# Row sums of a transposed macro tile two units ahead, block transposes spread over four units

**Profiler page.** One profiled execution on the slowest core, in us unless ns is written; L12 is line 12 of the kernel. 1 busy time (PEld: TensorE's weight loads), 2 busy tenths in 40 slices (PEclk: granted clock), 3 DMA queues, 4 the chain that ended last, 5 costly groups with the idle time before them and its releaser, 6 DMA issues. The chain is left out here.

```text
span 2615.1 us, 33425 instructions
## 1 busy us (share of the span) xinstructions
PE 2574.4 (98%) x12792; PEld 2123.6 (81%) x12792; DVE 1591.8 (61%) x2312; ACT 763.1 (29%) x1132; POOL 864.6 (33%) x906
## 2 busy tenths in 40 slices
PE   7999999999999999999999999999999999999999
PEld 6888888888888887888788887888788878877887
DVE  6554445544554564564644645776877687676667
ACT  4333333333333231222212212222322332232222
POOL 1344344444444313323333233222222322222223
PEclk9999999999999999999999999999999999999999
DMA  4133333545444437768688687785577558645654
GB/s 167 65 128 118 130 131 112 129 120 137 120 117 128 121 141 274 253 223 322 224 293 277 220 316 228 270 269 193 193 279 259 191 193 289 243 166 221 233 197 137
DMA packets 286027, 511.95 MB, mean 196 GB/s; under 512 B 132944, under 2 KB 181200, under 8 KB 272080
## 3 DMA queue, kind: packets, MB, share of 16 engines
q1 hardware_dynamic: 285904, 510.35, 57.7%
HBM read 406.73 MB, written 103.55 MB: 195 GB/s over the span
## 5 line engine op out<-in xcount | busy, mean ns | idle before, releaser
L423 PE MATMUL ps<-XCh,WU 128*128 128x512 f32 x1512 | 592.0, 392 | 12.7 <-DVE p L1336 6.3
L424 PE MATMUL ps<-XCl,WU 128*128 128x512 f32 x1512 | 589.7, 390 | 0.0
L425 PE MATMUL ps<-XCh,WU 128*128 128x512 f32 x1512 | 589.4, 390 | 0.0
L738 POOL TENSOR_TENSOR hh<-C 128x512 f32<-128x512 f32 x108 | 150.6, 1395 | 824.9 <-ACT C L928 824.9
L729 POOL TENSOR_TENSOR UTl<-hh,UTh 128x512 fp32r<-128x512 f32 x216 | 285.9, 1346 | 320.2 <-ACT UTh L893 320.2
L423 PEld LDWEIGHTS ps<-XCh,WU 128*128 128x128 f32 x1512 | 284.5, 188 | 79.2 <-DVE p L1336 7.6
L423 PE MATMUL ps<-WD,UTh 128*128 128x512 f32 x864 | 338.4, 392 | 10.1 <-DVE res L1262 4.6
L424 PE MATMUL ps<-WD,UTh 128*128 128x512 f32 x864 | 337.0, 390 | 0.0
L425 PE MATMUL ps<-WD,UTl 128*128 128x512 f32 x864 | 336.9, 390 | 0.0
L425 PEld LDWEIGHTS ps<-XCh,WU 128*128 128x128 f32 x1512 | 284.6, 188 | 59.6
L424 PEld LDWEIGHTS ps<-XCl,WU 128*128 128x128 f32 x1512 | 284.6, 188 | 58.8
(11 more groups left out here) (143 smaller groups left out, 3758.0 us busy)
## 6 DMA issues: line engine op xcount, KB each, us to landing
WU<-wu_dram SPq DMA_DIRECT2D x108, 1792.0 KB, 7.3
WD<-wd_dram SPq DMA_DIRECT2D x216, 512.0 KB, 5.5
xT_dram<-stage SPq DMA_DIRECT2D x56, 256.0 KB, 4.3
stage<-xT_dram SPq DMA_DIRECT2D x56, 256.0 KB, 7.3
xt<-L_attn_hidden_states SPq DMA_DIRECT2D x32, 256.0 KB, 2.6
x_dram<-rc SPq DMA_DIRECT2D x32, 256.0 KB, 2.0
wu_dram<-stage SPq DMA_DIRECT2D x64, 128.0 KB, 2.2
wu_dram<-bl SPq DMA_DIRECT2D x64, 128.0 KB, 2.1
```

The lines of the kernel that those rows point to most:

```text
L423: pe.matmul(dst, lh, rh, start=start, stop=False, skip_group_check=True)
L424: pe.matmul(dst, lh, rl, start=False, stop=False, skip_group_check=True)
L425: return pe.matmul(dst, ll, rh, start=False, stop=stop, skip_group_check=True)
L738: pool.tensor_tensor(hh[:, s % 2, u, 1], C21[:], C22[:], ALU.mult).then_inc(hh2_ok, 1)
```

**Starting point.**

| quantity | value |
|---|---|
| time, median of 3 runs | 2620.3 us (2619.66 to 2621.29) |
| profiled execution, its own time | 2616.93 us |
| span of the profile | 2615.1 us |
| TensorE busy | 2574.4 us (98%) |
| VectorE busy | 1591.8 us (61%) |
| ScalarE busy | 763.1 us (29%) |
| GpSimd busy | 864.6 us (33%) |
| granted TensorE clock, mean | 0.998 |

**Reference program.**

```python
def _L0_attn_ref(hidden_states, ...):            # h: after retention and its output product
    residual = h + residual
    h = rmsnorm(residual, mlp_norm_w)
    gate, y = jnp.split(h @ gate_w, 2, axis=-1)  # 512 -> 2 x 1408
    return residual + gate * jax.nn.sigmoid(gate) * y @ down_w

def _L0_ffn_ref(x, w_gate, w_up, w_down):        # 512 -> 2048 -> 512
    h = silu(x @ w_gate) * (x @ w_up)
    return _sparsify_2to4(h) @ w_down

x = x + _L0_attn_ref(_layernorm(x), ...)
x = x + _L0_ffn_ref(_layernorm(x), ...)
```

**Patch.** A new buffer `sums` holds the four sums of row blocks of the next macro tile. They are made in units 8 and 9 of a macro tile, and no longer at its end in buffers that the units use too. The normalizing and block transposing of eight row blocks of 512 goes from two units of four blocks (3 and 7) to four units of two blocks (3 to 6), with the normalized rows in `sums` as the place between. Both halves are loaded in units 0 and 1, with statistics in units 1 and 2; the transposed rows are stored in units 4 and 6 and loaded back in unit 7, and these transfers are issued after the weight loads of their unit. The operands are then made by 7 roundings and 7 rests of 1024 elements each (before: 11 roundings, 11 rests and 8 sums of 512 or 1024). The first loads of down weights go from unit 1 to unit 3, the first residual loads from unit 1 to units 4 and 5. At the end of a macro tile, ScalarE's and GpSimd's work for the left-over down products changes its place among the other work; the waits of unit 0 that the shared buffers called for are gone. The compiler's scratch space for dynamic DMA is set to 512.

```diff
-STAT_UNITS, NORM_UNITS = (1, 5), (3, 7)
+LOAD_UNITS, STAT_UNITS, TURN_UNITS, STORE_UNITS, BACK_UNIT, SUMS_UNITS = (0, 1), (1, 2), (3, 4, 5, 6), (4, 6), 7, (8, 9)
+SCALAR_UNIT = 3
...
+        sums = sb(ctx, "sums", [P, 4, 2, TOK])
+        ordered = sums[:].rearrange("p a k t -> p (a k) t")
...
 # SyncE, unit n
                 if n == 1:
                     sp.wait_ge(x2_out, 16 * STEPS)
+                if n == 3:
                     for k in range(WD_SLOTS):
                         load_down(k)
-                    for half in range(2):
-                        load_res(0, half)
-                if macro < MACROS - 1:
-                    if f == 0:
-                        load_half(macro + 1, 0)
...
+                if n in (4, 5):
+                    load_res(0, n - 4)
...
                 for k in after:
                     load_down(k + WD_SLOTS)
+                if macro < MACROS - 1:
+                    if f in LOAD_UNITS:
+                        load_half(macro + 1, LOAD_UNITS.index(f))
+                    if f in STORE_UNITS:
+                        store_turned(macro + 1, STORE_UNITS.index(f))
+                    if f == BACK_UNIT:
+                        load_xT(macro + 1)
...
 # GpSimd, unit n
+                if macro >= 4:
+                    for k in early:
+                        rest(k)
                 hidden2(n)
-                if n + 1 in MACRO_FIRST and n + 1 < UNITS:
-                    for k in sum(downs_between(macro), []):
+                if macro < 4:
+                    for k in early:
                         rest(k)
+                for k in late:
+                    rest(k)
...
 # ScalarE, last unit of a macro tile
                 if last:
-                    early, late = downs_between(macro)
+                    if macro >= 4:
+                        for k in early:
+                            hidden_round(k)
                     turned_round(macro + 1, 0)
-                    for k in early:
-                        hidden_round(k)
+                    turned_round(macro + 1, 1)
                 act.wait_ge(sum_ok, 5 * n + 5)
                 act.activation(C21[:], C21[:], ACT.Silu).then_inc(sg2_ok, 1)
                 if last:
-                    for i in range(1, 3):
+                    waiting = late if macro >= 4 else early + late
+                    for i in range(2, 7):
                         turned_round(macro + 1, i)
-                    for k in late:
-                        hidden_round(k)
-                    for i in range(3, 11):
-                        turned_round(macro + 1, i)
+                        if i - 2 < len(waiting):
+                            hidden_round(waiting[i - 2])
...
 # VectorE
+            def row_sums(macro, part):
+                S = [by_block(sums[:, i]) for i in range(4)]
+                dve.wait_ge(xT_in, 128 * macro)
+                dve.wait_ge(turned, BSUB * macro)
+                if part == 0:
+                    dve.tensor_tensor(S[0], A22, A21, ALU.add).then_inc(sums_ok, 1)
+                    dve.wait_ge(sums_ok, made + 1)
+                    dve.tensor_tensor(S[1], S[0], A11, ALU.subtract).then_inc(sums_ok, 1)
+                else:
+                    dve.tensor_tensor(S[2], A11, A21, ALU.subtract).then_inc(sums_ok, 1)
+                    dve.wait_ge(sums_ok, made + 2)
+                    dve.tensor_tensor(S[3], A12, S[1], ALU.subtract).then_inc(sums_ok, 1)
+
+            def turned_rest(macro, i):
+                c = OPERANDS[i]
+                dve.wait_ge(xh_ok, rounded(macro) + i + 1)
...
+                dve.tensor_tensor(lo_, src, hi_.bitcast(F32), ALU.subtract).then_inc(xd_ok, 1)
...
-                if f in STAT_UNITS and macro < MACROS - 1:
-                    half_stats(macro + 1, STAT_UNITS.index(f))
-                if f in NORM_UNITS and macro < MACROS - 1:
-                    half_turn(macro + 1, NORM_UNITS.index(f))
+                if macro < MACROS - 1:
+                    if f in STAT_UNITS:
+                        half_stats(macro + 1, STAT_UNITS.index(f))
+                    if f in TURN_UNITS:
+                        turn(macro + 1, TURN_UNITS.index(f))
+                    if f in SUMS_UNITS:
+                        row_sums(macro + 1, SUMS_UNITS.index(f))
                 if n + 1 in MACRO_FIRST and n + 1 < UNITS:
-                    turned_rest(macro + 1, 0, 1)
+                    first = 4 if macro < 4 else 1
+                    for i in range(first):
+                        turned_rest(macro + 1, i)
                     for k in downs_after(n):
                         if ends_group(k):
                             add_down(k)
-                    turned_rest(macro + 1, 1, 19)
+                    for i in range(first, 7):
+                        turned_rest(macro + 1, i)
...
-    nc = _bacc.Bacc("TRN2", target_bir_lowering=False, num_devices=1)
+    nc = _bacc.Bacc("TRN2", target_bir_lowering=False, num_devices=1, dynamic_dma_scratch_size=512)
```

More of the change, by code:

```diff
@@ L145 @@
 SUM_UNITS = {6: 0, 9: 1}
-STAT_UNITS, NORM_UNITS = (1, 5), (3, 7)
+LOAD_UNITS, STAT_UNITS, TURN_UNITS, STORE_UNITS, BACK_UNIT, SUMS_UNITS = (0, 1), (1, 2), (3, 4, 5, 6), (4, 6), 7, (8, 9)
+SCALAR_UNIT = 3
+OPERANDS = C_P1, C_P6, C_P5, C_P7, C_P2, C_P3, C_P4
 GAP = 16
@@ L158, in rounded @@
 def rounded(macro):
-    return 16 + 11 * (macro - 1) if macro else 0
+    return 16 + 7 * (macro - 1) if macro else 0
 def split_done(macro):
-    return 22 + 19 * (macro - 1) if macro else 0
+    return 22 + 7 * (macro - 1) if macro else 0
 def job_stored(job, piece):
@@ L334, in build_program @@
         xn_ok = sem("xn_ok")
-        half_in = sem("half_in")
+        half_in = [sem(f"half_in{i}") for i in range(2)]
         half_stat = sem("half_stat")
@@ L343, in build_program @@
         xT_in = sem("xT_in")
+        sums_ok = sem("sums_ok")
         xt_ps = sem("xt_ps")
@@ L511, in load_half @@
                 src = x2_batches[macro] if macro < 4 else y_batches[macro - 4]
-                if half:
-                    sp.wait_ge(turned, SUB * (2 * macro - 1))
-                elif macro == 1:
+                if macro == 1:
                     sp.wait_ge(xt_ps, 8)
@@ L517, in load_half @@
                     sp.wait_ge(xd_ok, split_done(macro))
-                sp.dma_start(halves[half], src[:, SUB * half:SUB * half + SUB]).then_inc(half_in, 16)
+                sp.dma_start(halves[half], src[:, SUB * half:SUB * half + SUB]).then_inc(half_in[half], 16)
             def store_turned(macro, half):
@@ L663, in first_xn_scalars, with half_scalars @@
                 pool.tensor_tensor(rs8[:], ms8[:, 2], minus_half, ALU.pow).then_inc(rs8_ok, 1)
[L665 to L670, removed]
+            def half_scalars(macro):
+                mean, var = mv8[:, :, 0], mv8[:, :, 1]
+                square, mean_square, moment = (ms8[:, i] for i in range(3))
+                pool.wait_ge(half_mv, BSUB * macro)
+                need(pool, half_rs, macro - 1)
                 if macro < 4:
                     pool.tensor_tensor(square, mean, mean, ALU.mult).then_inc(half_ms, 1)
-                    pool.wait_ge(half_ms, 3 * e + 1)
+                    pool.wait_ge(half_ms, 3 * macro - 2)
                     pool.tensor_tensor(mean_square, square, var, ALU.add).then_inc(half_ms, 1)
-                    pool.wait_ge(half_ms, 3 * e + 2)
-                    pool.tensor_tensor(moment, mean_square, rms_eps[:, 0:SUB], ALU.add).then_inc(half_ms, 1)
-                    pool.wait_ge(half_ms, 3 * e + 3)
-                else:
-                    pool.tensor_tensor(moment, var, ln_eps[:, 0:SUB], ALU.add).then_inc(half_ms, 1)
-                    pool.wait_ge(half_ms, 18 + e - 5)
-                pool.tensor_tensor(rs8[:, 0:SUB], moment, minus_half[:, 0:SUB], ALU.pow).then_inc(half_rs, 1)
+                    pool.wait_ge(half_ms, 3 * macro - 1)
+                    pool.tensor_tensor(moment, mean_square, rms_eps, ALU.add).then_inc(half_ms, 1)
+                    pool.wait_ge(half_ms, 3 * macro)
+                else:
+                    pool.tensor_tensor(moment, var, ln_eps, ALU.add).then_inc(half_ms, 1)
+                    pool.wait_ge(half_ms, 9 + macro - 3)
+                pool.tensor_tensor(rs8[:], moment, minus_half, ALU.pow).then_inc(half_rs, 1)
             def job_combos(job):
@@ L747, in _ @@
                 macro, f, _, _ = unit(n)
+                last = n + 1 in MACRO_FIRST and n + 1 < UNITS
+                early, late = downs_between(macro) if last else ([], [])
                 for k in downs_after(n):
@@ L751, in _ @@
                     add_input(macro, SUM_UNITS[f])
+                if f == SCALAR_UNIT and macro < MACROS - 1:
+                    half_scalars(macro + 1)
+                if macro >= 4:
+                    for k in early:
+                        rest(k)
                 hidden2(n)
-                if f in STAT_UNITS and macro < MACROS - 1:
```

(123 more changed lines are left out.)

7 lines of the change are left out of this document (removed).

**Predicted.** TensorE, busy for 98% of the span, was taken to bound the kernel. Gains of 6.3 + 1.9 + 2 + 2.6 = 12.8 us, less 1.8, left 11 us: 2609 us, between 2603 and 2618 in 8 cases of 10.

**Outcome.** New time over old: 0.9967, so close to no change.

The changed kernel takes 2611.7 us (median of 11 runs, 2606.5 to 2614.5), the kernel before 2619.7 us (11 runs, 2618.5 to 2621.3). The ratio is 0.9967 with a 95% interval of 0.9959 to 0.9976: 8 us faster, 0.33%. The profiled execution took 2608.1 us, its span is 2606.3 us (2615.1 before).

A forecast was written before the change was run, and what follows sets the result against it.

The forecast's parts named there:

- TensorE's waits are all there is to win: Whole kernel: matmuls unchanged, so only TensorE's waits near seven macro-tile ends and in the second part's first units can be won.
- The waits for p: Last three macro tiles: TensorE waits 2.1 us in each for VectorE's sum p; all 6.3 us expected to vanish.
- The residual sums: TensorE's 4.6 us of waits behind them: 2.7 at the very end stay, the other 1.9 us should go.
- GpSimd's rests: Seven macro-tile ends, 4.2 us of waits: about 2 go at the last three for their new order, 2 stay.
- The longer wait for unit weights: Early in the second part: 2.6 us should go with later first loads of down weights and residuals.
- The allowance of 1.8 us for remainders and new small waits: Whole kernel: 1.8 us taken off the 12.8 us of summed gains, leaving 11 us.
- The way named as the strongest to the other side: Unit 8: late rows hold TensorE 2.5 us in each of seven macro tiles, 17.5 us, 2627 us; slower by over 0.2%: 0.09.

**Why the prediction was right in direction, and which of its steps missed.**

The main cause of the measured 8 us: TensorE no longer waits for unit weights in the first units (6.3 us by the starts of the units, the half clock behind the second wait included), and the seven ends of macro tiles are shorter (11.0 us), because sums made ahead no longer hold up VectorE, ScalarE and GpSimd there; against that the changed kernel loses 7.4 us because VectorE waits for rows that come back late. With 1.1 us lost ahead of the first unit this makes the 8.8 us between the two profiled spans. The first gain and the loss were tested by runs; that the sums shortened the ends is read from the traces, and the new order of ScalarE's work, the fewer and longer operations and the new scratch size were not tested by themselves.

That the forecast of 2609 us came so close to 2611.7 was in part luck: the gains were 17.3 us where it added up 12.8, and the losses 8.5 us where it allowed 1.8.

- *"TensorE's waits are all there is to win":* right. The matmul count is the same, and every gain and loss found is a wait of TensorE or the clock behind one.
- *The waits for p, a sum that VectorE makes in every unit, 6.3 us expected to vanish because VectorE is 5 us ahead at the end of a macro tile:* nearly right, they fell to 1.4 us. That the place of the row sums counts was tested: with the four sums made in the last unit, ahead of the residual sums, the kernel took 2638.8 us, and TensorE waited 36.7 us for the residual sums in place of 9.8. That is not the test of p: its wait stayed at 1.4 us there, and the old place of the sums, behind the residual sums, was not tried in the changed kernel.
- *The residual sums, 1.9 us outside the tail expected to go:* wrong in sign. They grew to 7.1 us, 2.4 at each of the last three ends. The step failed at durations taken as constants: the change moved GpSimd's rests of the left-over down products beside VectorE's masked products, and these took 2.89 us in place of 1.28. With GpSimd's old order alone the kernel took 2601.4 us, the products 1.28 us again, and this wait was gone from those ends. The Trainium skill, "SBUF — State Buffer", section "Who interferes with whom", says that a VectorE instruction with two SBUF inputs contends with a GpSimd instruction that reads SBUF, since its second input comes through the read interface they share. The trace agrees: the two-input products slowed (1.28 to 2.89 us), and the residual sums with one PSUM input did not (2.47 us either way).
- *GpSimd's rests, 2 of 4.2 us expected to go, at the last three ends for their new order:* all 4.2 went from the list. The half at the last three ends did go with the order, in exchange for the wait above: with the old order 2.4 us came back there. The half at the first four, put down as staying, went because ScalarE no longer waited there (6.91 us at the first end) for VectorE's sums before it rounded what GpSimd needs. These four ends gave 6.2 of the 11.0 us by the starts of the units.
- *The longer wait for unit weights, 2.6 us, credited to the later first loads:* the size was too small, and the credit went to the wrong transfers. Both waits (4.2 us) went and the half clock with them. With the first loads put back alone, one wait of 4.7 us near 990 us returned and the kernel took 2615.5 us, while the longer wait, near 1020 us, stayed away: so the first loads go with the shorter one, which the forecast left out. For the longer one the traces point to the rows: in the kernel before, a store of transposed rows, which itself waited 5.4 us for VectorE, and a load of rows went out ahead of the unit's weights, and these were issued at 1010.3 us and landed 11.1 us later; in the changed kernel, with the load three units earlier and the store behind the weights, it was 1008.4 and 9.3. The queue's new order alone, in the old kernel, also removed both waits, but gained only 2.4 us in the first units and made that kernel 2634.1 us long, because rows issued last in unit 9 came too late for the last unit.
- *The allowance of 1.8 us for remainders and new small waits:* this is the most mis-sized term of the sum, 8.5 us by the traces (7.4 behind the late rows, 1.1 ahead of the first unit). The way named as the strongest to the other side, rows that come late and a VectorE that waits in order, did happen: it cost 7.4 us in four of seven macro tiles, where the forecast had priced it at 2.5 us in all seven. VectorE waited up to 9.0 us, and the first two sums took about 2 us each in place of 1.2. With the sums made one unit later the wait for the rows was gone and the kernel took 2606.6 us, but 6.2 of the 7.4 us came back as delay at the first four ends, where the later sums pushed back the residual sums; this gain is not clear of the scatter of the runs.

That the transfer itself should go first does not follow. Issued first in unit 7, the rows no longer held VectorE, but TensorE waited 24.8 us for down weights and the kernel took 2637.2 us. The Trainium skill, "DMA: Bandwidth & Descriptors", section "Queues, rings and completion order", says that each DMA engine consumes descriptors in the order of its ring. The trace agrees: 2 MB put in front, on engines already full (a share of 1.04), let the down weights land after 13.6 us there, against 9.7 in the changed kernel at the same place.

**What to carry to other kernels.**

When every engine runs in written order, try a later place for the consumer of a late transfer before moving the transfer forward: here the first cost nothing on the queue, though most of what it won was lost again at the ends, and the second starved the weights. Give work that goes off an engine's end a place with slack on both engines that touch the same memory, since the durations of a profile hold only for the neighbours it was taken with. And a queue order that is wrong in one schedule can be right in another: test it together with the schedule it was made for. An engine that waits in its written order holds up everything behind the wait: in the kernel before, sums that VectorE made late reached TensorE by way of ScalarE and GpSimd.

**What the runs showed of the hardware that was not expected.**

- A wait of TensorE costs more than its length. Behind each of the waits of 2.6 to 5.9 us in the second part of the eight traces the granted clock fell from 2.4 to 1.2 GHz for a few matmuls, which took 0.63 us each in place of 0.39. Behind waits of 1.9 to 2.4 us it fell in some cases and not in others: in the changed kernel behind one of three like waits of 2.4 us. Most such stretches cost about 1.6 us, the longest, behind a wait of 4.7 us, about 2.8. The kernel with the rows first had ten of them and a mean clock of 0.994. The changed kernel's runs scatter over 8 us, those with a clock of 0.999 between 2606.5 and 2611.2 us, those with 0.997 between 2611.7 and 2614.5, the two with 0.998 at 2608.1 and 2614.1.
- GpSimd's subtraction of two 128x512 tiles, itself slowed from about 1.3 to 2 us, lengthened VectorE's instructions that read two SBUF tiles to 1.6 times and more: three rests of 1024 elements took 3.48 us alone and 5.69 us beside it. Which engine pays went with which began first: at each of the last three ends of the kernel before, GpSimd's product began 0.37 us ahead of VectorE's rest, and the rest took 2.32 us, the product 1.61; with GpSimd's old order in the changed kernel the rest began 0.06 us ahead, and took 1.22 us, the product 2.33. That the start decides was not tested by itself.
